# A four-layer graph network on one core: source one-hots built by ScalarE, double-buffered strips, a rearranged start, and key comparisons in four pairs

## The chip, the cores and the metric

One core of a Trainium2 chip runs the kernel. The metric is the device time of one execution in microseconds (us). A core has TensorE (matrix products, PE in the rows), VectorE (DVE), ScalarE (ACT), GpSimd (POOL), and SyncE (SP), which here only issues DMAs.

## The reference, cut to what matters

There are 3125 nodes with 256 features and 53125 edges (`src`, `dst`, sorted by `dst`). Four layers follow each other, each with a residual and a layer norm:

```
x = _layernorm(x + _L0_gnn_ref(x, edge_attr_64, src, dst, ...))   # attention: score from Q[dst], K[src] and an edge MLP; softmax per dst; sum of V[src]
x = _layernorm(x + _L1_gnn_ref(x, edge_index, edge_weight, W, b)) # two hops of msg = segment_sum(norm * h[src], dst)
x = _layernorm(x + _L2_gnn_ref(x, edge_weight1, W, b, src, dst))  # agg = segment_sum(feat[src] * eweight, dst)
x = _layernorm(x + _L3_gnn_ref(x, W, b, src, dst))                # three hops of h = segment_sum(h[src], dst), no edge weights
```

Every hop gathers one row per edge by `src` and sums the rows per `dst`.

## The kernel before, in words

Each engine runs its own program; semaphores order them. Nodes are padded to 25 blocks of 128 (`NB`), edges to 52 groups (`NG`) of 8 tiles of 128.

**The start.** For each of 25 blocks SyncE loads a block of the transposed `x` (`load_xt`, two slots `xst`), TensorE makes Q, K and V (`qkv`, line 1157, 12 matmuls), ScalarE copies them to `qkv_out` (line 829, two buffers), and SyncE stores them to `q_table` and `kv_table` (lines 517 and 518). SyncE's queue is in program order: the first blocks' loads, 28 loads of constants, then block by block a load, two stores, one block of plain `x` (line 521) and `free_qkv`, which waits for the landing of an earlier block's stores and lets ScalarE reuse its buffer. VectorE meanwhile checks the edge lists and then adds a bias to all of `x_rows` (line 2058). After the last block SyncE writes a mask to DRAM (lines 620 to 622), and GpSimd begins to gather.

**Seven passes.** The value pass (attention) is first. GCN1, GCN2 and SAGE (`GROUPED`) follow: GpSimd gathers one tile's 128 rows with each indirect DMA (line 795, 416 a pass), VectorE makes weighted one-hots of `dst` (`prepare`, line 1846), TensorE multiplies the two per group (`group_sums`, line 1336), VectorE adds the sums to a window of `acc` (`add_sums`, line 1937). Three iterations behind, a finished block goes through `stage_block`, `turn_rows`, `rows_step`, `product` and `norm_step` and is stored as a row of the next pass's table. The last three passes (SG1 to SG3) need no gathers: they multiply by a dense matrix of edge counts (line 1525).

**Strips.** That matrix is built inside GCN2 and SAGE (`BUILDS`), two calls per iteration of two groups. A call of `strip_onehots` on VectorE makes 8 one-hots of the source's low digits (`oh_src`, line 2051, 128 columns each) and 8 of a key of source block and destination (`oh_key`, line 2054, 400 columns each: the "row of key comparisons"). `strip` on TensorE (line 1414) multiplies them, `strip_copy` on ScalarE (line 1006) copies the counts out, and `store_counts` on SyncE writes them. There is one buffer for `oh_key` and `oh_src`, so each call first waits for the strip before (`strip_done`). The loop body is `both` on VectorE and `late` on TensorE and ScalarE. `Fori` is a loop on the engine; an `i` range in Python is unrolled.

## Time and profile before

| | |
|---|---|
| median of 3 executions | 3160.42 us (3157.69 to 3172.73) |
| the profiled execution: its time / its span | 3165.2 / 3163.4 us |
| busy share of the span: PE, DVE, ACT, POOL | 75%, 63%, 26%, 54% |
| granted TensorE clock, mean | 0.884 of full speed |
| PE's last stage, line 1525 (dense passes) | 19% of the span on the chain that ended last |

The span runs from the first to the last recorded instruction. A row of the trace has a start, a duration, the engine and line, what is written and read, and in brackets the idle time of the engine before it and what ended it. Durations of neighbours on one engine overlap: an instruction's record ends when its last write is in, and the next has begun by then.

### The profile page before, as it was taken

Reading aid. Unit: us, or ns where it says so; the run is one execution under the profiler, and the core shown is the slowest. Engines: PE = TensorE matmul, PEld = TensorE weight load, DVE = VectorE, ACT = ScalarE, POOL = GpSimd, SP = SyncE. Lnnn points to the kernel's source line nnn. Section 1 sums busy time; section 2 is a strip of 40 time slices with the busy share of each in tenths; the row PEclk is TensorE's granted clock in tenths of the full one; section 3 lists DMA queues with packets and bytes.
Section 4 is the critical chain, followed back from the end, with each engine's and each line's share of the span. In section 5 each row is a group of like instructions: output and inputs, shape, how many; then the busy total and the mean of one; then the engine's idle time right before and its main releaser. Section 6 shows DMA issues by size and latency. Waiting matters only on the chain. (4 is left out here: it accounts for less than half of the span.)

```text
span 3163.4 us, 64227 instructions
## 1 busy us (share of the span) xinstructions
PE 2384.6 (75%) x17807; PEld 1866.7 (59%) x17807; DVE 1980.2 (63%) x6068; ACT 816.6 (26%) x1912; POOL 1697.8 (54%) x1779
## 2 busy tenths in 40 slices
PE   7788888888455566556666665677777799999998
PEld 5445444444355555545545554556665578888887
DVE  3488888887655555567887886788888731111222
ACT  3467777676000000001111111111111321111100
POOL 0477666662477777767777774777777400000000
PEclk9899999999678877888888787898888889999999
DMA  6798777873233333334344442343333222232332
GB/s 207 226 273 260 237 237 236 243 234 109 70 109 109 109 111 109 109 95 122 121 124 126 125 125 77 121 123 122 107 118 120 97 83 101 96 104 99 109 119 89
DMA packets 186026, 435.96 MB, mean 138 GB/s; under 512 B 43251, under 2 KB 89705, under 8 KB 185961
## 3 DMA queue, kind: packets, MB, share of 16 engines
q0 software_dynamic: 93184, 272.74, 29.0%
q1 hardware_dynamic: 89178, 159.17, 15.5%
q10 hardware_dynamic: 3600, 3.28, 0.3%
q8 instruction: 30, 0.49, 0.1%
q14 instruction: 34, 0.28, 0.0%
HBM read 390.51 MB, written 44.51 MB: 138 GB/s over the span
## 5 line engine op out<-in xcount | busy, mean ns | idle before, releaser
L795 POOL DMA_INDIRECT gath<-h_table,idx_slot x1248 | 1241.7, 995 | 371.3 <-issue 343.1
L1336 PE MATMUL banks<-onehot,gath 128*128 128x128 f32 x4992 | 755.5, 318 | 341.2 <-DMA gath<-h_table,idx_slot 313.1
L1336 PEld LDWEIGHTS banks<-onehot,gath 128*128 128x128 f32 x4992 | 724.7, 230 | 387.7 <-DMA gath<-h_table,idx_slot 293.7
L1525 PE MATMUL banks<-gath,misc 128*128 128x256 bf16 x1875 | 515.4, 275 | 0.0
L1525 PE MATMUL banks<-acc,misc 128*128 128x256 bf16 x2500 | 418.0, 276 | 8.3 <-DVE gath L2186 3.2
L1414 PE MATMUL banks<-gath 128*128 128x400 bf16 x832 | 214.0, 416 | 241.5 <-DVE gath L2054 241.3
L1006 ACT ACTIVATE misc<-banks 128x400 f32 (+1 forms) x208 | 93.4, 501 | 856.6 <-PE banks L1414 856.6
L2054 DVE TENSOR_SCALAR gath<-w_qkv 128x400 bf16<-128x400 f32 x832 | 293.0, 423 | 0.0
L1414 PEld LDWEIGHTS banks<-gath 128*128 128x128 bf16 x832 | 89.8, 116 | 343.4 <-DVE gath L2054 267.9
L1525 PEld LDWEIGHTS banks<-acc,misc 128*128 128x128 bf16 x2500 | 243.5, 98 | 48.6 <-DVE gath L2186 13.6
L793 POOL DMA_INDIRECT rh<-kv_table,idx_slot x208 | 215.4, 1035 | 100.1 <-issue 53.8
L793 POOL DMA_INDIRECT gath<-kv_table,idx_slot x208 | 213.4, 1026 | 95.8 <-issue 57.8
L1846 DVE TENSOR_SCALAR onehot<-iota_f,rel,ew_pad 128x128 f32<-128x128 f32 x832 | 225.2, 359 | 36.0 <-DVE x_rows L2029 18.6
L1937 DVE TENSOR_TENSOR acc<-acc,banks 128x256 f32 x156 | 64.8, 415 | 238.1 <-PE banks L1336 223.3
L1975 DVE SCALAR_TENSOR_TENSOR x_rows<-banks,node,x_rows 128x256 f32 (+1 forms) x50 | 24.2, 484 | 296.6 <-ACTq L1134 296.6
L1525 PE MATMUL banks<-rh,misc 128*128 128x256 bf16 x1250 | 204.7, 273 | 0.0
L1525 PEld LDWEIGHTS banks<-gath,misc 128*128 128x128 bf16 x1875 | 185.0, 99 | 22.9
L2051 DVE TENSOR_SCALAR gath<-iota_f,src_lo 128x128 bf16<-128x128 f32 x832 | 176.7, 301 | 0.2 <-issue 0.2
L1240 PE MATMUL banks<-w_qkv,w 64*128 64x512 f32 x424 | 154.5, 662 | 28.7 <-ACT onehot L888 13.6
L888 ACT ACTIVATE onehot<-banks,b1c 128x512 f32<-128x512 f32 x212 | 133.1, 678 | 13.9 <-PE banks L1240 13.9
L1525 PEld LDWEIGHTS banks<-rh,misc 128*128 128x128 bf16 x1250 | 122.3, 98 | 14.1
L1860 DVE TENSOR_REDUCE rh<-prod 128x32 f32<-128x1024 f32 x104 | 126.9, 1220 | 3.6
(235 smaller groups left out, 3219.9 us busy)
## 6 DMA issues: line engine op xcount, KB each, us to landing
misc<-counts SPq DMA_DIRECT2D x75, 800.0 KB, 4.2
counts<-misc SPq DMA_DIRECT2D x26, 800.0 KB
gath<-h_table,idx_slot POOLq DMA_INDIRECT x1248
rh<-in_dst_rows SPq DMA_DIRECT2D x106, 128.0 KB
w_qkv<-in_ef_t SPq DMA_DIRECT2D x106, 128.0 KB
q_win<-q_table SPq DMA_DIRECT2D x210, 64.0 KB
rh<-mask_dram SPq DMA_DIRECT2D x424, 8.0 KB
kv_table<-onehot SPq DMA_DIRECT2D x25, 256.0 KB, 2.2
```

Of the source, the lines that this page charges most:

```text
L793: pool.indirect_dma_start(ring[m][:, t, :], None, source, row_index).then_inc(ring_in[m][t // HALF], 16)
L795: pool.indirect_dma_start(row_slot[:, k, t, :], None, source, row_index).then_inc(gath_done[k][t // HALF], 16)
L888: nc.scalar.activation(hid[:, u, :], banks[:, HID_BANK + half, :], ACT.Relu, bias=b1c[:, c:c + 1]).then_inc(hid_evac, 1)
L1006: last = nc.scalar.activation(c_build[:, :, bass.ds(at + j * KW, KW)], banks[:, bank, 0:SC].rearrange("p (c n) -> p c n", n=KW), ACT.Copy)
L1240: nc.tensor.matmul(banks[:, HID_BANK + half, :], w1[half * FE:(half + 1) * FE, c * P:(c + 1) * P], ef[half * FE:(half + 1) * FE, k, :], st ...
L1336: last = nc.tensor.matmul(banks[:, 3 * k + c, 0:P], row_slot[:, k, t, c * P:(c + 1) * P], onehot[:, k, t, :], start=(t == 0), stop=(t == T ...
L1414: last = nc.tensor.matmul(banks[:, bank, 0:SC], oh_src[:, j * ST + t, :], oh_key[:, j * ST + t, :], start=(t == 0), stop=(t == ST - 1))
L1525: last = nc.tensor.matmul(banks[:, slot, 0:D], c_slot[:, slot, c, :], parts[n % 2][j][:, c, :], start=(c == 0 and j == 0), stop=(c == NB - ...
L1846: last = nc.vector.tensor_scalar(onehot[:, k, t, :], iota_f[:, :], r, w[:, bass.ds(g * TG + t, 1)], ALU.is_equal, ALU.mult)
L1860: V.tensor_reduce(s_ring[:, at:at + HALF * HEADS], prod_half.rearrange("p t (h d) -> p (t h) d", h=HEADS), AX.X, ALU.add).then_inc(red_don ...
L2051: V.tensor_scalar(oh_src[:, j * ST + t, :], iota_f[:, :], src_lo[:, bass.ds(tile0[j] + t, 1)], None, ALU.is_equal)
L2054: last = V.tensor_scalar(oh_key[:, t, :], key_iota, key_tile[:, k, t:t + 1], None, ALU.is_equal)
```

## The change

Five things change. (1) `oh_src` is no longer made by VectorE but by ScalarE, in `src_onehots`: 8 Abs of 128x128 and 2 Relu of 128x512 a call. (2) `oh_key` and `oh_src` have two buffers each, `strip` runs half an iteration later on TensorE, `strip_copy` and `src_onehots` are placed anew in ScalarE's loop, and the waits on `strip_done` are for the strip two calls back. (3) After each second key comparison of a row but the last, VectorE waits for its own last one (`key_pair`). (4) SAGE builds strips in 24 of its 26 iterations. (5) At the start there are four slots for the transposed `x`; the constants' loads are split into 13 that VectorE and GpSimd wait for at first and 15 more, with blocks' loads and stores between them; the mask, the first edge features and destination rows are issued before the last block's end; and the bias is added to 20 blocks early and to 5 late.

```diff
--- before.py
+++ after.py
...
-        oh_key = upper[:, 0:ST * SC].bitcast(BF16).rearrange("p (t n) -> p t n", t=2 * ST)
-        oh_src = upper[:, ST * SC:ST * SC + ST * P].bitcast(BF16).rearrange("p (t n) -> p t n", t=2 * ST)
+        oh_key = [upper[:, k * ST * SC:(k + 1) * ST * SC].bitcast(BF16).rearrange("p (t n) -> p t n", t=2 * ST) for k in range(2)]
+        src_slots = [upper[:, 2 * ST * SC + j * ST * P // 2:2 * ST * SC + (j + 1) * ST * P // 2] for j in range(3)] + [prod_flat[:, 3 * D:4 * D]]
+        oh_src = [[t.bitcast(BF16).rearrange("p (t n) -> p t n", t=ST) for t in src_slots[2 * k:2 * k + 2]] for k in range(2)]
...
+        N_LOADS = 13
+        N_LATER = 15
...
+        def strip_iterations(q):
+
+            return NG // 2 if q == PASS_GCN2 else 2 * (NB - NG // 4)
...
-                sp.wait_ge(qkv_done, b + 1)
+                wait(sp, qkv_done, b - XT + 3 if not isinstance(b, int) or b >= XT else 0)
...
-            load_xt(0, 0)
-            load_xt(1, 1)
+            for b in range(XT):
+                load_xt(b, b)
...
-            load_xt(2, 0)
-            store_qkv(0, 0)
...
+            for n, (dst, src) in enumerate(loads + later):
+                sp.dma_start(dst, src).then_inc(loaded if n < N_LOADS else later_in, 16)
+                if n == 9:
+                    load_xt(XT, 0)
+                    store_qkv(0, 0)
+                elif n == 17:
+                    load_xt(XT + 1, 1)
+                    store_qkv(1, 1)
+                    free_qkv(0, 0)
...
+            load_xt(XT + 2, 2)
+            store_qkv(2, 0)
+            load_x(0, x_in)
+            load_x(1, x_in)
+            free_qkv(1, 0)
...
+            with sp.Fori(1, (NB - XT) // XT) as i:
+                for k in range(XT):
+                    load_xt(i * XT + (k + XT), k)
+                    store_qkv(i * XT + k, k % 2)
+                    load_x(i * XT + k, x_in)
+                    free_qkv((k + 1) % 2, i * (XT // 2) + ((k + 1) // 2 - 1))
...
+                if b == NB - 1:
...
+                if b == NB - 2:
+                    sp.wait_ge(mask_made, 2)
+                    sp.dma_start(mask_dram[0, 2 * P:2 * P + EP].rearrange("(p j) -> p j", p=P), mask_run).then_inc(mask_stored, 16)
...
+            sp.wait_ge(mask_stored, 48)
+            sp.sem_inc(qkv_free, 2)
...
+                    if first:
+                        load_q(g, (0, 1))
...
+                def src_onehots(q, i, k):
+
+                    n = BUILDS.index(q) * NG
+                    calls = i * 2 + (n + k)
+                    tile0 = [act.value_load(tile0_i[0:1, bass.ds(calls * 2 + j, 1)], min_val=0, max_val=NT - ST) for j in range(2)]
+                    wait(act, strip_done, calls)
+                    for j in range(2):
+                        for t in range(ST):
+                            last = nc.scalar.activation(oh_src[k][j][:, t, :], iota_f[:, :], ACT.Abs, scale=-1.0,
+                                                        bias=src_lo[:, bass.ds(tile0[j] + t, 1)])
+                    last.then_inc(src_far, 1)
+                    act.wait_ge(src_far, calls + 1)
+                    for j in range(2):
+                        last = nc.scalar.activation(oh_src[k][j], oh_src[k][j], ACT.Relu, scale=-1.0, bias=ONE)
+                    last.then_inc(src_ready, 1)
...
-                        if q in BUILDS:
+                        if q in BUILDS and (not static or i <= last_strips):
+                            strip_copy(q, i - 1, 1)
+                        if q in BUILDS and (not static or i < last_strips):
+                            src_onehots(q, i, 1)
+                        turn_block(q, b)
+                        roots(q, b)
+                        if q in BUILDS and (not static or i < last_strips):
                             strip_copy(q, i, 0)
-                        turn_block(q, b)
-                        if q in BUILDS:
-                            strip_copy(q, i, 1)
-                        finish_block(q, b)
+                        finish_rows(q, b)
                         if q == PASS_SAGE and not (isinstance(b, int) and b == 0):
                             keep_y(b - 1)
-
+                        if q in BUILDS and (not static or i + 1 < last_strips):
+                            src_onehots(q, i + 1, 0)
...
+                    if last_strips == NG // 2:
+                        strip_copy(q, NG // 2 - 1, 1)
...
+                    pe.wait_ge(src_ready, i * 2 + (n + k + 1))
...
                         turn_rows(q, b)
-                        if q in BUILDS:
-                            strip(q, i, 0)
+                        if q in BUILDS and (not static or i <= last_strips):
+                            strip(q, i - 1, 1)
                         group_sums(q, i * 2 + 1, 1, i)
                         turn_back(q, b)
                         product(q, b)
-                        if q in BUILDS:
-                            strip(q, i, 1)
-
+                        if q in BUILDS and (not static or i < last_strips):
+                            strip(q, i, 0)
...
+                    if last_strips == NG // 2:
+                        strip(q, NG // 2 - 1, 1)
...
+            dve.wait_ge(later_in, 16 * N_LATER)
...
+            dve.wait_ge(x_in, 16 * EARLY)
+            link(V.tensor_tensor(x_rows[:, 0:EARLY, :], x_rows[:, 0:EARLY, :], bias[:, 0, :].unsqueeze(1).to_broadcast([P, EARLY, D]), ALU.add))
...
-                    dve.wait_ge(strip_done, s + 1)
+                    wait(dve, strip_done, s)
...
                     last.then_inc(key_done, 1)
-                    for j in range(2):
-                        for t in range(ST):
-                            V.tensor_scalar(oh_src[:, j * ST + t, :], iota_f[:, :], src_lo[:, bass.ds(tile0[j] + t, 1)], None, ALU.is_equal)
                     dve.wait_ge(key_done, s + 1)
                     for t in range(2 * ST):
-                        last = V.tensor_scalar(oh_key[:, t, :], key_iota, key_tile[:, k, t:t + 1], None, ALU.is_equal)
+                        last = V.tensor_scalar(oh_key[k][:, t, :], key_iota, key_tile[:, k, t:t + 1], None, ALU.is_equal)
+                        if t % 2 and t < 2 * ST - 1:
+                            last.then_inc(key_pair, 1)
+                            dve.wait_ge(key_pair, s * (ST - 1) + (t // 2 + 1))
                     last.then_inc(oh_strip, 1)
...
-                dve.wait_ge(b2_loaded, 16 * NB + 16)
-                link(V.tensor_tensor(x_rows[:, :, :], x_rows[:, :, :], bias[:, 0, :].unsqueeze(1).to_broadcast([P, NB, D]), ALU.add))
+                dve.wait_ge(x_late, 16 * (NB - EARLY))
+                link(V.tensor_tensor(x_rows[:, EARLY:NB, :], x_rows[:, EARLY:NB, :],
...
+                        builds = q in BUILDS and (not isinstance(i, int) or i < last_strips)
                         prepare(q, i * 2 + 1, 1, i)
-                        if q in BUILDS:
+                        if builds:
                             strip_onehots(q, i, 0)
                         add_sums(q, i * 2, 0)
                         rows_step(q, b)
```

**The start on SyncE.** These are DMAs of SyncE's queue from the end of the constants' loads on (`bias<-in_L_b` and `b2b<-in_b` are constants, `prod<-in_x_t` is a block of transposed `x`, `q_table` and `kv_table` a block's stores). Before:

```order
L510 DMA bias<-in_bo 128x256
L510 DMA bias<-in_L_b 128x256 x3
L511 DMA b2b<-in_b 128x8
L486 DMA prod<-in_x_t 128x2x128
L517 DMA q_table<-onehot 128x256
L518 DMA kv_table<-onehot 128x512
```

And now, from the tenth constant on:

```order
L541 DMA chunk_i<-in_chunk_base 128x53
L499 DMA prod<-in_x_t 128x2x128
L530 DMA q_table<-onehot 128x256
L531 DMA kv_table<-onehot 128x512
L541 DMA gath<-in_strip_first 128x106
L541 DMA w<-in_W 128x2x8
L541 DMA bias<-in_L_b 128x256
L541 DMA b2c<-in_b_t 128x1
L541 DMA w<-in_W 64x256 x2
L541 DMA b1c<-in_b_t 128x2
L541 DMA ew_pad<-in_ew_t 128x416
L499 DMA prod<-in_x_t 128x2x128
```

Block 0's stores moved from behind 28 constants to behind 10, and the third and fourth blocks' loads, which had stood behind all of them or later, now stand ahead of the first.

**GCN2's loop on TensorE.** One iteration: `banks<-onehot,gath` are a group's sums, `stage` and `rows` are turns of a block, `w_lin,turned` its product, and the 128x400 matmuls are a strip. Before:

```order
L1336 MATMUL banks<-onehot,gath 128x128 x16
L1352 REGISTER_ALU
L1370 MATMUL banks<-ident,stage 128x128 x2
L1409 REGISTER_ALU
L1414 MATMUL banks<-gath 128x400 x8
L1328 REGISTER_ALU
L1336 MATMUL banks<-onehot,gath 128x128 x16
L1375 REGISTER_ALU
L1377 MATMUL banks<-ident,rows 128x128 x2
L1400 MATMUL banks<-w_lin,turned 128x256 x2
L1409 REGISTER_ALU
L1414 MATMUL banks<-gath 128x400 x8
```

And now:

```order
L1433 REGISTER_ALU
L1451 MATMUL banks<-ident,stage 128x128 x2
L1490 ISA
L1496 MATMUL banks<-gath 128x400 x4
L1496 MATMUL banks<-gath,prod 128x400 x4
L1409 REGISTER_ALU
L1417 MATMUL banks<-onehot,gath 128x128 x16
L1456 REGISTER_ALU
L1458 MATMUL banks<-ident,rows 128x128 x2
L1481 MATMUL banks<-w_lin,turned 128x256 x2
L1490 REGISTER_ALU
L1496 MATMUL banks<-gath 128x400 x8
```

The places hold strips of other calls now: the first is the second strip of the iteration before (one of its source tiles lies in `prod`), the last is the first strip of this iteration.

**A row of key comparisons on VectorE** now, with its waits (`w_qkv` holds the keys); before, the eight stood in one run behind eight 128-column comparisons, and only the first waited:

```order
L2151 TENSOR_SCALAR gath<-w_qkv 128x400 [waits key_done]
L2151 TENSOR_SCALAR gath<-w_qkv 128x400
L2154 ISA
L2151 TENSOR_SCALAR gath<-w_qkv 128x400 [waits key_pair]
L2151 TENSOR_SCALAR gath<-w_qkv 128x400
L2154 REGISTER_ALU
L2151 TENSOR_SCALAR gath<-w_qkv 128x400 [waits key_pair]
L2151 TENSOR_SCALAR gath<-w_qkv 128x400
L2154 REGISTER_ALU
L2151 TENSOR_SCALAR gath<-w_qkv 128x400 [waits key_pair]
L2151 TENSOR_SCALAR gath<-w_qkv 128x400
```

The row is cut in four pairs; the wait itself is not an instruction of VectorE's pipeline.

## Rows read from the trace of the kernel before

**Rows 1.** Busy time by stage: start:end, length, each engine's busy us.

```profile
0.00:112.00 112.00, 74.94 (x305) 59.05 (x307) 38.88 (x88) 37.30 (x40) 3.84 (x8) 0.90 0.63 200
818.80:1347.30 528.50, 312.12 (x2102) 290.45 (x2102) 310.08 (x1358) 37.44 (x92) 405.63 (x442) 0.79 0.37 109
1363.00:1913.10 550.10, 353.18 (x2211) 286.49 (x2212) 438.07 (x1562) 76.01 (x189) 427.16 (x442) 0.83 0.40 122
1913.10:1944.10 31.00, 16.00 (x70) 10.24 (x68) 15.13 (x45) 5.58 (x15) 0.20 (x1) 0.67 0.12 43
1944.10:2492.60 548.50, 387.60 (x2390) 319.15 (x2391) 437.33 (x1564) 86.92 (x232) 425.60 (x442) 0.86 0.39 117
```

**Rows 2.** Gathers of GCN1, GCN2, SAGE: busy us, mean ns, idle before.

```profile
L795 POOL DMA_INDIRECT gath<-h_table,idx_slot x416 | 400.2, 962 | 123.8 <-issue 112.0 <-PE banks L1336 6.7 <-POOL idx_slot L789 4.1
L795 POOL DMA_INDIRECT gath<-h_table,idx_slot x416 | 421.6, 1013 | 123.8 <-issue 115.4 <-POOL idx_slot L789 4.1 <-PE banks L1336 3.3
L795 POOL DMA_INDIRECT gath<-h_table,idx_slot x416 | 420.0, 1010 | 123.8 <-issue 115.7 <-POOL idx_slot L789 4.1 <-PE banks L1336 3.0
```

**Rows 3.** The start in order of time: start us, us, engine, line.

```profile
31.02 0.81 ACT L829 ACTIVATE onehot<-banks 128x768 f32<-128x768 f32 x1
...
61.23 11.25 PE L1157 MATMUL banks<-w_qkv,prod 128*128 128x256 f32 x48 [1.10 <-DMA prod<-in_x_t]
...
95.56 0.81 ACT L829 ACTIVATE onehot<-banks 128x768 f32<-128x768 f32 x1 [1.72 <-SPq L525]
...
97.68 0.81 ACT L829 ACTIVATE onehot<-banks 128x768 f32<-128x768 f32 x1 [1.31 <-SPq L525]
...
104.15 6.83 DVE L2058 TENSOR_TENSOR x_rows<-x_rows,bias 128x6400 f32<-128x6400 f32 x1 [4.18 <-DMA x_rows<-in_x]
105.52 0.34 SPq L620 DMA_DIRECT2D mask_dram<-gath  x1
...
107.83 3.21 POOL L807 COPY idx_slot<-src_i 128x16 int32<-128x16 int32 x1 [83.44 <-DMA mask_dram<-gath]
...
112.00 1.14 POOL L793 DMA_INDIRECT gath<-kv_table,idx_slot  x1 [0.96 <-POOL idx_slot L807]
```

**Rows 4.** GpSimd and VectorE round a long gather of GCN2.

```profile
1622.05 2.79 DVE L2054 TENSOR_SCALAR gath<-w_qkv 128x400 bf16<-128x400 f32 x8
...
1622.47 3.18 POOL L795 DMA_INDIRECT gath<-h_table,idx_slot  x1 [0.30 <-issue]
...
1624.75 0.42 DVE L1937 TENSOR_TENSOR acc<-acc,banks 128x256 f32 x1
...
1625.08 0.42 DVE L2005 TENSOR_TENSOR ysum<-banks,pre_b 128x256 f32<-128x256 f32 x1
1625.53 0.43 DVE L2006 BATCH_NORM_STATS2 stats<-ysum 128x6 f32<-128x256 f32 x1
```

**Rows 5.** First and last of 13 long gathers, and one under an ordinary row.

```profile
1413.15 3.07 POOL L795 DMA_INDIRECT gath<-h_table,idx_slot  x1 [0.30 <-issue]
...
2394.78 2.06 POOL L795 DMA_INDIRECT gath<-h_table,idx_slot  x1 [0.31 <-issue]
...
1580.83 1.04 POOL L795 DMA_INDIRECT gath<-h_table,idx_slot  x1 [0.30 <-issue]
```

**Rows 6.** Ends of GCN2 and of SAGE, in order of time.

```profile
1915.59 4.16 PE L1336 MATMUL banks<-onehot,gath 128*128 128x128 f32 x32
...
1924.97 0.42 ACT L989 ACTIVATE tab_row<-x_rows 128x256 f32 x1 [0.83 <-DVE x_rows L2029]
...
2494.25 4.92 PE L1336 MATMUL banks<-onehot,gath 128*128 128x128 f32 x32
...
2503.17 0.29 ACT L919 ACTIVATE std<-mv,eps 128x1 f32<-128x1 f32 x1
```

**Rows 7.** ScalarE's one-hots in the value pass: ns min/median/max.

```profile
L872 ACT ACTIVATE rh<-iota_f,strip_rel x106: 384/387/403, 123.9 to 771.3; 128x128 f32<-128x128 f32 x106
L877 ACT ACTIVATE rh<-rh,den_floor x53: 721/722/723, 111.1 to 760.0; 128x512 f32<-128x512 f32 x53
```

More of the change, by code:

```diff
@@ L285, in gnn_program @@
         path_known = sem("path_known")
-        xt_in = [sem(f"xt_in{k}") for k in range(2)]
+        xt_in = [sem(f"xt_in{k}") for k in range(XT)]
         qkv_done = sem("qkv_done")
@@ L541, in _ @@
-            free_qkv((NB - 1) % 2, (NB - 1) // 2)
-            for b in range(NB - 3, NB):
-                load_x(b)
+            for n, (dst, src) in enumerate(loads + later):
[7 more added lines that the diff above has]
+                    free_qkv(0, 0)
@@ L1082, in windows_path @@
+                    for i in range(looped, NG // 2):
                         late(i)
```

180 lines of the change are left out of this document (113 added, 67 removed).

## The prediction

> **What bounds the kernel now.** I read the busy time by stage first [rows 1]. Up to 112.0 us nothing is gathered: GpSimd is busy for 3.84 us there. In GCN1, GCN2 and SAGE GpSimd shows 406 to 427 us busy of 528.5, 550.1 and 548.5, and looks like an engine with room. The view of its gathers corrects that [rows 2]: the idle time before 416 gathers is 123.8 us in all three passes alike, 0.30 us for each, though the three do different work on the other engines. A wait for TensorE or VectorE would differ from pass to pass; this is GpSimd's own step from one gather to the next. So in these passes GpSimd issues without a pause and sets the time, and TensorE (353 to 388 us busy) and VectorE (437 to 438 us) keep up with room in between. What differs is the mean of one gather: 962, 1013 and 1010 ns. The difference by 416 is 51 x 0.416 = 21.2 us for GCN2 and 48 x 0.416 = 20.0 us for SAGE, and the passes are 21.6 and 20.0 us longer than GCN1. All that GCN2 and SAGE lose against GCN1 is therefore the length of their gathers.
>
> Where it goes is seen in order of time [rows 4]. A gather that begins at 1622.47, 0.42 us into a row of eight key comparisons, takes 3.18 us. The row ends at 1624.84 and the gather at 1625.65, 0.81 us later, though two operations of VectorE on PSUM follow the row without a gap. GpSimd was held by the key comparisons, and not by VectorE being busy. Thirteen gathers of the two passes are like that: nine take 3.06 to 3.38 us and four 2.06 us; the first and the last are shown, with one of 1.04 us, which is what a gather under a row usually takes [rows 5]. Their excess over 1.04 us is 9 x 2.2 + 4 x 1.0 = 23.8 us. The remaining 41.2 - 23.8 = 17.4 us are about 0.1 us on each of the gathers under rows.
>
> The end of a pass is serial: 31.0 us from the end of GCN2's gathers to SAGE's first [rows 1].
>
> **The change part by part.**
>
> *The start.* ScalarE copies block 2 at 31.02 and block 24 at 97.68, 22 steps of 3.03 us [rows 3]. Block 2 is that late because its transposed `x` is issued behind 28 constants. In the new order block 1's stores stand behind 18 constants and block 2's load behind none. At about 0.48 us a DMA (an estimate from the 0.43 us of rows of this queue and its steps) block 2 is copied near 21 us, block 3 near 29 (it waits for `free_qkv` behind the last ten constants) and block 4 near 32. From there each block costs the slowest of two rounds. SyncE's is copy 0.81 + 1.72 us until the copy behind it may start = 2.53 us. TensorE's is 11.25 / 4 = 2.81 us a block when it does not wait. With loads four blocks ahead it need not wait, so 20 x 2.8 = 56 us put the last copy at 88, 9.7 us earlier.
>
> From the last copy (97.68) to the first gather (112.00) it is 14.3 us now [rows 3]. GpSimd's small copy there takes 3.21 us and ends at 111.04, just after VectorE's 6.83 us addition ends at 110.98; elsewhere it takes some 0.2 us. The addition moves ahead for 20 blocks; the 5 that remain cost 6.83 / 5 = 1.4 us, and part of these may still collide. I take 2.3 us back. The mask's write and its landing (105.52 to 107.83, 2.3 us) move ahead of the last block. Three loads of `x` there become one, and the two edge-feature loads come in: nearly even. SyncE's wait for the last store's landing stays, and now the waits for the stores and for the mask are one behind the other in the same place, which gives some more. I take 6.3 us for this part, bounds 3 and 8. Sum for the start: 16, bounds 11 (TensorE keeps waiting for half of its loads) and 20.
>
> By the Trainium skill, page "SBUF — State Buffer", section "Who interferes with whom", a VectorE instruction with two inputs in SBUF blocks a GpSimd instruction that reads SBUF until it ends; the addition and the 3.21 us copy are such a pair, and by that rule, the trace agrees, the copy falls to its own 0.2 us if nothing overlaps it.
>
> *The key comparisons.* Eight take 2.79 us where one lasts 0.42, so they start every (2.79 - 0.42) / 7 = 0.34 us and overlap. A VectorE operation that waits for the one before starts 0.03 us after its end: 1625.08 + 0.42 = 1625.50, then 1625.53 [rows 4]. A wait so costs 0.42 + 0.03 - 0.34 = 0.11 us, three a row 0.33 us, 100 rows 33 us of VectorE's time. Queued behind it are `add_sums`, `rows_step` and the next `prepare`. I cost it at nothing: VectorE idles 550.1 - 438.1 = 112 us of GCN2 [rows 1], each call also loses eight 128-column comparisons, and GpSimd does not wait for it. If that cover were gone the price would be the 33 us.
>
> What the waits buy: a held gather is let go at a pair's end, 0.34 + 0.42 = 0.76 us, not at the row's. 13 gathers held on average half a pair, 0.38, keep 5 of 23.8 us. That four shorter stretches catch more gathers than one is possible; doubling it costs 5 more. Of the 17.4 us of small lengthenings I take 2 to 3 back, for the source comparisons that are gone. Sum: GCN2 12, SAGE 9, together 21; bounds 8 (three times as many caught) and 35 (everything but a little gone).
>
> The skill has a rule against this. By the Trainium skill, page "VectorE: DVE Perf Modes", section "The DRAIN you can't avoid", the next operation does not start before the pipe is empty and a semaphore after each costs nothing extra; by it the waits would move nothing and open nothing. The trace differs: 0.34 us from start to start is less than the 0.42 us of one comparison. But it is a rival below.
>
> *Source one-hots on ScalarE.* 8 x 0.387 + 2 x 0.722 = 4.5 us a call at most [rows 7], 9.1 us an iteration of 550.1 / 26 = 21.2 us. ScalarE has 76.0 and 86.9 us busy in a pass, 2.9 and 3.3 us an iteration [rows 1]. Together 12.4 of 21.2 us. I cost it at nothing: the cover is GpSimd's 16 gathers, 20.6 us an iteration once the long ones are gone. In `late`, turns, roots and the table's row are queued behind these ten operations, and TensorE and VectorE wait for those. But a group's sums must only be ready two groups later.
>
> *Strips half an iteration later.* TensorE no longer waits for VectorE's row of the same iteration. In the loop this is worth nothing, since GpSimd does not wait for TensorE [rows 2]. At the ends of passes it is worth something. GCN2's last sums run from 1915.59 to 1919.75 although the last gather ended at 1913.10; SAGE's end at 2499.17 with the last gather's end at 2492.6 [rows 1, 6]. With the strip gone from ahead of them, half of the tiles can be summed before the last ones land: up to 2 us. The table's row at 1924.97 and the root at 2503.17 stand behind strip copies: 1 to 2 us. In SAGE's last two iterations there are no strips. I take 3 us for each end, bounds 1 and 5.
>
> *Fewer strips.* 100 calls instead of 104 and one store less: in the ends already counted.
>
> Sum: 16 + 21 + 6 = 43 us from the profiled execution's 3165.2: 3122. The median before is 4.8 us below that execution; I forecast in its terms, 3160.4 - 43 = 3117.
>
> **The rivals.**
>
> *The waits open nothing, or GpSimd is caught as often.* For it: the skill's rule above, and that most gathers under a row pass in 1.04 us with no gap at all, so a gap need not be what decides. Against it: the release at the row's end [rows 4]. The start and the ends remain, 22 us: 3138. 17 in 100.
>
> *VectorE no longer lengthens gathers at all.* For it: GCN1's 962 ns beside 310 us of VectorE. 41 + 22 = 63 us at the most, with a third of the small ones left about 57: 3103. 8 in 100.
>
> *ScalarE becomes the bound of GCN2 and SAGE (the slower side).* Between two `stage_block`s it must do 12.4 us of work, load two tile numbers a call, and wait in order for a turn, a product and two strips of TensorE. It decides when this round passes 20.6 us, that is when its waits pass 8.2 us. Every 0.1 us above is 5 us for 50 iterations; a round of 22 us makes the passes 50 x 0.8 = 40 us longer than now against 22 us won: 3178. Against it: that ScalarE idles 474 of 550 us today. 10 in 100 for a round somewhat above, half of it past the point where nothing is left.
>
> *The start brings nothing, since DMAs of blocks and constants compete:* 3133. 3 in 100.
>
> **How the numbers follow.** The forecast with its own range, 3106 to 3128, has 62 in 100. The range 3101 to 3138 takes in the second rival and the edge of the first, and leaves out the slower side. A measurement of this kernel tells 0.5%, 16 us, from no change. Faster by more: nearly all of the forecast, the two rivals at 3138 and 3103, and the start's: 88 in 100. Within: 7. Slower: 5.
>
> **What would show it.** The first gather at 96 us, block 24's copy at 88; TensorE's 12 matmuls of a block in 2.8 us without a wait for `x`. No gather in GCN2 and SAGE above 1.9 us, means near 985 ns, idle before them still 123.8 us. Key comparisons in pairs of 0.76 us with gaps of 0.03 us. ScalarE's busy time in GCN2 near 76 + 52 x 4 = 280 us. 28 us from GCN2's gathers to SAGE's. It would be wrong if the idle time before gathers grew (then ScalarE or TensorE is late), or if gathers of 1.3 to 1.8 us came in numbers.

## The result: 0.5% faster, where 1.4% was forecast

Before 3162.93 us (median of 20 executions, 3157.49 to 3175.05), after 3155.44 us (median of 20, 3120.82 to 3173.25); the ratio is 0.995 with a 95% interval of 0.9928 to 0.9971. The forecast was 3117 us with a range of 3101 to 3138. Of the 20 executions of the changed kernel six took 3120.8 to 3135.4 us and fourteen 3151.4 to 3173.3. The ratio leaves out the three longest of these twenty (3167.9, 3171.0 and 3173.3 us), which count as slow executions; with them the means give 0.996. The profiled one took 3158.75 us, with a span of 3156.6 us, so it shows the more frequent case.

Busy time by stage after the change, to be read against [rows 1]. The columns are start:end, length, and the busy us of TensorE, its weight loads, VectorE, ScalarE and GpSimd, then the granted clock. The stages are the start, GCN2, the turn to SAGE, and SAGE in two parts (3.3 us between the parts are in neither row).

```profile
0.00:94.80 94.80, 73.31 (x307) 59.74 (x307) 39.03 (x89) 37.72 (x42) 1.75 (x8) 0.94 0.76 233
...
1346.80:1880.20 533.40, 366.89 (x2216) 312.85 (x2217) 393.87 (x1157) 264.05 (x693) 410.50 (x442) 0.84 0.42 126
1880.20:1908.70 28.50, 15.92 (x66) 9.93 (x65) 13.69 (x33) 11.91 (x34) 0.19 (x1) 0.68 0.08 25
...
1908.70:2178.00 269.30, 189.11 (x1088) 154.86 (x1089) 183.97 (x539) 124.48 (x326) 204.09 (x221) 0.82 0.39 118
...
2181.30:2486.30 305.00, 230.14 (x1256) 183.98 (x1255) 194.50 (x577) 139.82 (x370) 205.19 (x221) 0.79 0.37 113
```

The start is 17.2 us shorter, GCN2 16.7 and the turn to SAGE 2.5. SAGE takes 577.6 us from the first gather to the end of the last, 29.1 more than before. The value pass is 1.8 us longer, GCN1 with the step behind it 0.8 shorter, and the end, from SAGE's last gather on, 0.5 us shorter. Together this is -6.8 us, and the spans differ by 3163.4 - 3156.6 = 6.8.

Gathers of GCN2 and of the two parts of SAGE after the change (busy us, mean ns, idle before and what ended it), against [rows 2]:

```profile
L834 POOL DMA_INDIRECT gath<-h_table,idx_slot x416 | 404.7, 973 | 123.8 <-issue 116.9 <-POOL idx_slot L828 4.1 <-PE banks L1417 1.8
```

```profile
L834 POOL DMA_INDIRECT gath<-h_table,idx_slot x208 | 202.1, 972 | 66.1 <-issue 56.4 <-PE banks L1417 6.7 <-POOL idx_slot L828 2.1
```

```profile
L834 POOL DMA_INDIRECT gath<-h_table,idx_slot x208 | 202.5, 974 | 102.2 <-PE banks L1417 50.8 <-issue 49.4 <-POOL idx_slot L828 2.0
```

A gather takes 973 ns on average in all three, none over 1.21 us; the long ones of [rows 4] and [rows 5] are gone in SAGE too. What grew is the idle time in SAGE's second part, where GpSimd now waits for TensorE's group sums (L1417) to free a buffer. Sixteen gathers, one iteration, take 20.5 us up to 2134 us of the trace, then 23.5, and 23.9 from 2158 on to near the end.

The cause can be read in one round of ScalarE and TensorE, that is one iteration of `late`. A short round first: ScalarE's strip copy (L1061), the end of the stage (L985), the other strip copy, the turn (L994) and the next round's strip copy.

```profile
2064.67 0.90 ACT L1061 ACTIVATE misc<-banks 128x400 f32 x2 [1.59 <-PE banks L1496]
...
2070.51 0.40 ACT L985 ACTIVATE stage<-acc 128x256 f32 x1
2074.22 0.90 ACT L1061 ACTIVATE misc<-banks 128x400 f32 x2 [3.31 <-PE banks L1496]
...
2079.52 0.57 ACT L994 ACTIVATE prod<-banks 128x512 f32<-128x512 f32 x1
...
2085.31 0.90 ACT L1061 ACTIVATE misc<-banks 128x400 f32 x2 [1.44 <-PE banks L1496]
```

And TensorE beside it: its transposes after the stage, with the matmuls behind them, and the product after the turn.

```profile
2071.04 0.43 PE L1464 MATMUL banks<-ident,prod 128*128 128x128 f32 x2 [3.11 <-ACT stage L985]
...
2071.53 1.03 PE L1448 MATMUL banks<-w_lin,stage 128*128 128x256 f32 x4
...
2080.23 2.07 PE L1481 MATMUL banks<-w_lin,prod 128*128 128x256 f32 x4 [2.75 <-ACT prod L994]
```

Each waits for the other, twice a round. ScalarE's two legs (strip copy, source one-hots, and then stage or turn) take 6.24 and 5.87 us, 12.11 together. TensorE's two legs (its matmuls, then the strip that ScalarE copies) take 3.31 and 5.22 us, 8.53 together. The sum is 20.64 us, where 16 gathers take 20.5 (20.3 to 20.8). So the round has no slack even when it is short. TensorE's last wait for a gather before SAGE's end is at 2014 us; from there on it waits for ScalarE alone, and it cannot catch up with GpSimd again. The same in SAGE's second part:

```profile
2262.11 0.90 ACT L1061 ACTIVATE misc<-banks 128x400 f32 x2 [4.95 <-PE banks L1496]
...
2267.41 0.57 ACT L994 ACTIVATE prod<-banks 128x512 f32<-128x512 f32 x1
...
2274.80 0.90 ACT L1061 ACTIVATE misc<-banks 128x400 f32 x2 [3.05 <-PE banks L1496]
...
2280.64 0.40 ACT L985 ACTIVATE stage<-acc 128x256 f32 x1
2286.00 0.90 ACT L1061 ACTIVATE misc<-banks 128x400 f32 x2 [4.96 <-PE banks L1496]
```

```profile
2281.17 0.68 PE L1464 MATMUL banks<-ident,prod 128*128 128x128 f32 x2 [3.11 <-ACT stage L985]
...
2282.08 1.91 PE L1448 MATMUL banks<-w_lin,stage 128*128 128x256 f32 x4
```

And the strip of eight matmuls, in the short round and in the long one:

```profile
2083.49 1.52 PE L1496 MATMUL banks<-gath 128*128 128x400 bf16 x8
...
2271.68 2.82 PE L1496 MATMUL banks<-gath 128*128 128x400 bf16 x8
```

ScalarE's legs are again 5.87 + 6.24 = 12.11 us. TensorE's are 6.82 + 4.96 = 11.78, because most of the same matmuls take longer: the four of L1448 1.91 us instead of 1.03, the strip 2.82 instead of 1.52. They run at the lower of TensorE's two clocks, 1.2 and not 2.4 GHz. (The four behind the turn, L1481, take 2.07 us in both rounds.) The round is 23.89 us, and GpSimd waits for it. There is no slack in it either: each time TensorE starts 0.13 us after ScalarE is done, and ScalarE as soon as the strip is.

GCN2 has the same two source steps and was spared, since its round is shorter: its blocks need neither the product of the stage (L1448) nor the second product (L1470). From one stage to the next it takes 18.93 us here, under the 20.5 of the gathers, and from 1368 to 1878 us TensorE waits for gathers above all.

```profile
1712.77 0.40 ACT L985 ACTIVATE stage<-acc 128x256 f32 x1
...
1731.70 0.40 ACT L985 ACTIVATE stage<-acc 128x256 f32 x1
```

```profile
PE banks L1417 <- DMA gath<-h_table,idx_slot: 105.0, 37, 4.7
```

The start in the trace of after, against [rows 3]: block 24's copy, the first write of the mask, the addition for five blocks, GpSimd's small copy, the first gather.

```profile
86.77 0.38 SPq L580 DMA_DIRECT2D mask_dram<-gath  x1
86.81 0.81 ACT L868 ACTIVATE onehot<-banks 128x768 f32<-128x768 f32 x1 [1.49 <-SPq L538]
...
92.32 1.49 DVE L2158 TENSOR_TENSOR x_rows<-x_rows,bias 128x1280 f32<-128x1280 f32 x1 [3.16 <-DMA x_rows<-in_x]
...
92.75 1.12 POOL L846 COPY idx_slot<-src_i 128x16 int32<-128x16 int32 x1 [73.43 <-SPq L588]
...
94.84 1.14 POOL L832 DMA_INDIRECT gath<-kv_table,idx_slot  x1 [0.97 <-POOL idx_slot L846]
```

### The profile page after: what moved, and what is told of

Its sections match the earlier page's. It is cut to its first block and busy times, and to the rows that moved or that the text cites. A ratio compares the mean times of both kernels' runs of the same rounds, so it can differ in the third digit from the quotient of the medians.

```text
span 3156.6 us, 64934 instructions
## 1 busy us (share of the span) xinstructions
PE 2436.0 (77%) x17775; PEld 1918.3 (61%) x17775; DVE 1873.8 (59%) x5197; ACT 1190.2 (38%) x2905; POOL 1662.8 (53%) x1779
## 5 line engine op out<-in xcount | busy, mean ns | idle before, releaser
L834 POOL DMA_INDIRECT gath<-h_table,idx_slot x1248 | 1208.1, 968 | 415.8 <-issue 334.9
L1417 PE MATMUL banks<-onehot,gath 128*128 128x128 f32 x4992 | 770.2, 322 | 390.3 <-DMA gath<-h_table,idx_slot 362.5
L1417 PEld LDWEIGHTS banks<-onehot,gath 128*128 128x128 f32 x4992 | 733.3, 233 | 435.3 <-DMA gath<-h_table,idx_slot 328.8
L2151 DVE TENSOR_SCALAR gath<-w_qkv 128x400 bf16<-128x400 f32 x800 | 338.3, 464 | 14.3 <-DVE w_qkv L2146 0.2
L1045 ACT ACTIVATE gath<-iota_f,src_lo 128x128 bf16<-128x128 f32 x600 | 186.2, 388 | 61.2 <-issue 61.1
L1061 ACT ACTIVATE misc<-banks 128x400 f32 (+1 forms) x200 | 89.7, 500 | 294.5 <-PE banks L1496 293.6
L1621 PEld LDWEIGHTS banks<-gath,misc 128*128 128x128 bf16 x1875 | 185.0, 99 | 22.7
L958 ACT ACTIVATE std<-mv,eps 128x1 f32<-128x1 f32 x75 | 22.1, 294 | 350.3 <-DVE mv L2108 350.3
L1496 PE MATMUL banks<-gath 128*128 128x400 bf16 x600 | 151.2, 401 | 0.0
L1182 ACT ACTIVATE tab_row<-banks,node 128x256 f32<-128x256 f32 x50 | 23.7, 474 | 282.9 <-PE banks L1621 282.9
```

What stands on the lines that cost most here:

```text
L834: pool.indirect_dma_start(row_slot[:, k, t, :], None, source, row_index).then_inc(gath_done[k][t // HALF], 16)
L1045: last = nc.scalar.activation(oh_src[k][j][:, t, :], iota_f[:, :], ACT.Abs, scale=-1.0, bias=src_lo[:, bass.ds(tile0[j] + t, 1)])
L1061: last = nc.scalar.activation(c_build[:, :, bass.ds(at + j * KW, KW)], banks[:, bank, 0:SC].rearrange("p (c n) -> p c n", n=KW), ACT.Copy)
L1417: last = nc.tensor.matmul(banks[:, 3 * k + c, 0:P], row_slot[:, k, t, c * P:(c + 1) * P], onehot[:, k, t, :], start=(t == 0), stop=(t == T ...
L1496: last = nc.tensor.matmul(banks[:, bank, 0:SC], oh_src[k][j][:, t, :], oh_key[k][:, j * ST + t, :], start=(t == 0), stop=(t == ST - 1))
L1621: last = nc.tensor.matmul(banks[:, slot, 0:D], c_slot[:, slot, c, :], parts[n % 2][j][:, c, :], start=(c == 0 and j == 0), stop=(c == NB - ...
```

## The experiments

Four groups of runs, each compared with runs of the kernel before on the same chip; there its medians were 3169.5 to 3183.6 us, so the ratios are what is compared. The first four kernels of the table shared one group, the next four another, the next three a third, and one_wait was alone.

| kernel | median us | ratio | 95% interval |
|---|---|---|---|
| turn_first | 3194.34 | 1.003 | 1.0018 to 1.0042 |
| src_dve_sage | 3131.56 | 0.9837 | 0.9815 to 0.9859 |
| no_waits | 3161.06 | 0.9912 | 0.9882 to 0.9943 |
| before_waits | 3229.67 | 1.014 | 1.0113 to 1.0167 |
| after_again | 3161.26 | 0.9928 | 0.9899 to 0.9956 |
| src_in_waits | 3117.68 | 0.9817 | 0.9795 to 0.984 |
| src_in_waits_nw | 3115.45 | 0.9801 | 0.9778 to 0.9824 |
| half_src_sage | 3116.02 | 0.9809 | 0.9787 to 0.9832 |
| start_only | 3153.36 | 0.9937 | 0.9917 to 0.9958 |
| src_dve_both_nw | 3137.56 | 0.9885 | 0.9857 to 0.9912 |
| src_dve_both | 3167.26 | 0.9981 | 0.9964 to 0.9997 |
| one_wait | 3117.18 | 0.9836 | 0.9823 to 0.985 |

**turn_first.**

```diff
-                            src_onehots(q, i, 1)
                         turn_block(q, b)
                         roots(q, b)
+                            src_onehots(q, i, 1)
```

> The changed kernel, with one edit on ScalarE: in each late iteration of GCN2 and SAGE the turn and the roots of a block stand ahead of the source one-hots of the second strip, not behind them. ScalarE's work stays the same, to the instruction. Theory (ScalarE's queue holds TensorE up: the chain from the stage of a block over its turn, product and strips is longer than the 20.6 us of 16 gathers): the turn comes some 4 us earlier, the round falls under 20.6 us, SAGE's gathers end about 540 us after the first instead of 578.6, and the kernel takes 3115 to 3125 us in all runs. Rival one (VectorE is late because of its own waits): no change, 3155 us. Rival two (TensorE's clock falls in SAGE for a reason of its own): no change, SAGE still shows a stretch of 1.48 us a gather.

It got slower, against my theory as I had put it. SAGE's gathers took 591 us, and GCN2's 543. TensorE's and ScalarE's waits in SAGE from 2141 to 2524 (total us, times, longest):

```profile
PE banks L1464 <- ACT stage L985: 126.5, 16, 8.3
```

```profile
ACT misc L1061 <- PE banks L1496: 94.2, 16, 5.9
ACT std L958 <- DVE mv L2108: 88.7, 16, 5.8
```

TensorE no longer waits for the turn, but 7.9 us a round for the next block's stage. The source step had only moved to another place of the same round, now behind the root, for which ScalarE idles 5.5 us until VectorE has summed the product. So it isn't the turn's delay that counts, but everything ScalarE does between two things that it is waited for. Since no instruction was added here, this also speaks against ScalarE's load as such: the order alone moved the time.

**src_dve_sage.**

```diff
 def src_onehots(q, i, k):
+    if q == PASS_SAGE:
+        return
...
+                    if q == PASS_SAGE:
+                        for j in range(2):
+                            for t in range(ST):
+                                last = V.tensor_scalar(oh_src[k][j][:, t, :], iota_f[:, :], src_lo[:, bass.ds(tile0[j] + t, 1)], None, ALU.is_equal)
+                        last.then_inc(src_ready, 1)
```

> The changed kernel, with the source one-hots of SAGE made by VectorE, ahead of its key comparisons, as before; in GCN2 ScalarE still makes them. Double buffers, the waits between key comparisons and the order of strips stay. Theory (ScalarE's queue is the bound of SAGE): ScalarE's round loses 9 us, SAGE's gathers take 535 to 545 us, the kernel 3115 to 3125 us. Rival one (VectorE is late): VectorE gets about 4 us more an iteration, SAGE is as long as in the changed kernel or longer, 3155 us or above. Rival two (TensorE's clock by itself): 3155 us.

SAGE's gathers took 548 us instead of 578, and no execution lay above 3134.3. With the source step off ScalarE the steady 23.9 us rounds are gone; both rivals had this kernel at 3155 us or above. The total misses 3115 to 3125, but that range was in absolute time, and on this chip the kernel before took 3183.55 us. The gathers miss my 535 to 545 us, as their mean is 986 ns and GpSimd waits for TensorE towards the end here too (14.7 us):

```profile
L834 POOL DMA_INDIRECT gath<-h_table,idx_slot x416 | 410.2, 986 | 133.2 <-issue 113.3 <-PE banks L1418 14.7 <-POOL idx_slot L828 4.1
```

**no_waits.**

```diff
-                        if t % 2 and t < 2 * ST - 1:
-                            last.then_inc(key_pair, 1)
-                            dve.wait_ge(key_pair, s * (ST - 1) + (t // 2 + 1))
```

> The changed kernel without VectorE's three waits for its own last operation in a row of key comparisons. If the waits are what shortened the gathers of GCN2, their mean goes back from 973 towards 1010 ns, gathers of 3 us return, and GCN2's gathers take 545 to 550 us instead of 534. If instead the source one-hots' leaving VectorE did it, GCN2 stays at 534 to 540 us. SAGE: by the theory that ScalarE's round is the bound there, it stays near 570 us, and the total is 3155 to 3170 us; by the rival that VectorE's waits make it late, SAGE falls to 548 us and the total to 3125 to 3140 us.

Gathers of GCN2 and of SAGE without the waits:

```profile
L834 POOL DMA_INDIRECT gath<-h_table,idx_slot x416 | 404.1, 971 | 123.7 <-issue 114.1 <-PE banks L1417 4.6 <-POOL idx_slot L828 4.1
```

```profile
L834 POOL DMA_INDIRECT gath<-h_table,idx_slot x416 | 403.9, 971 | 171.4 <-issue 104.5 <-PE banks L1417 61.8 <-POOL idx_slot L828 4.1
```

Nothing comes back: 971 ns, the longest gather 1.18 us. In the changed kernel the waits do nothing for the gathers, to which the prediction gave all but 2 to 3 us of GCN2's 12. And SAGE is as long as with them, 580 us, so that they are not what makes it long either. The double buffers and the later strips are still in this kernel; src_dve_both_nw, below, tells them from the missing source comparisons.

**before_waits.** The same three lines put into the kernel before.

> The kernel before, with nothing but the three waits in each row of key comparisons. If the waits alone let the held gathers go, GCN2 and SAGE each lose 10 to 16 us: 3130 to 3143 us. If they open nothing by themselves (the double buffers or the missing source comparisons did it), 3160 us or, with 33 us of waits on the path, more. ScalarE's round is that of before, so no theory expects a slow SAGE.

1.4% slower, where 1% faster was expected. Gathers of GCN2, and what TensorE waits for from 1570 to 1949:

```profile
L796 POOL DMA_INDIRECT gath<-h_table,idx_slot x416 | 409.9, 985 | 172.6 <-issue 109.2 <-PE banks L1337 58.3 <-POOL idx_slot L790 4.1
```

```profile
PE banks L1415 <- DVE gath L2055: 136.9, 32, 7.5
```

Here the waits do free the gathers: 985 ns instead of 1013, and none above 1.6 us. But TensorE's strips wait 4.3 us each for the key row of the same iteration, and GpSimd waits 58.3 us for TensorE in GCN2. A gain of 12 us in gathers is paid with 49 us of idle time (172.6 - 123.8). The row of eight is also longer than I had worked out, as one of the changed kernel shows:

```profile
1506.45 3.46 DVE L2151 TENSOR_SCALAR gath<-w_qkv 128x400 bf16<-128x400 f32 x8
```

Without waits such a row takes 2.79 us [rows 4]. That is 3.46 - 2.79 = 0.67 us for three waits, 0.22 us each, twice my 0.11.

**after_again.** The changed kernel unchanged, in the second group of runs.

> The changed kernel as it is, on the same chip as the other three. Expected: 0.3 to 0.7% faster than before, with most runs in the longer group and some 35 us below it.

It came as expected, at the edge of the range (0.7% faster): ten of twelve executions at 3158 to 3167 us, one at 3120.2, one at 3142.9.

**src_in_waits.** Each source step stands where ScalarE would wait anyway.

```diff
                         stage_block(q, b)
+                            src_onehots(q, i, 0)
                             strip_copy(q, i - 1, 1)
-                            src_onehots(q, i, 1)
                         turn_block(q, b)
+                            src_onehots(q, i, 1)
                         roots(q, b)
...
-                            src_onehots(q, i + 1, 0)
```

> The changed kernel with the same work on every engine, in another order on ScalarE: the source one-hots of a first strip stand behind the stage of the block (where ScalarE waited 3.3 to 5.0 us for a strip of TensorE), those of a second strip behind the turn and ahead of the root (where it waited 3.5 us for VectorE). Theory (the round from ScalarE to TensorE and back is a closed chain, 20.5 us at the higher and 23.7 us at the lower clock, and both source steps of 3.8 us lie in it): they now lie beside TensorE's work, the round falls to 13 to 16 us, GpSimd's 20.6 us decide again, SAGE's gathers take 535 to 545 us as GCN2's do, and the kernel is 1.3 to 2% faster than before in all runs, with none at the longer times. Rival (ScalarE's 12.2 us of work are the matter, or TensorE's clock falls by itself): as the changed kernel, SAGE 575 us.

This settles it. The work is the same to the instruction, and the kernel takes 3116.2 to 3122.6 us in all executions. From 2181.3 to 2437 the changed kernel and this one:

```profile
2181.30:2437.00 255.70, 191.26 (x1023) 151.08 (x1022) 166.78 (x490) 123.08 (x325) 169.98 (x184) 0.79 0.35 107
```

```profile
2181.30:2437.00 255.70, 191.31 (x1207) 163.52 (x1206) 185.56 (x550) 130.61 (x345) 196.34 (x213) 0.92 0.42 128
```

In the same stretch TensorE is busy for as long, but gets through 1207 matmuls instead of 1023, at a granted clock of 0.92 instead of 0.79. What it waits for has changed over to the gathers, and GpSimd's idle time in SAGE is its own step again:

```profile
PE banks L1416 <- DMA gath<-h_table,idx_slot: 64.4, 38, 4.0
```

```profile
L834 POOL DMA_INDIRECT gath<-h_table,idx_slot x416 | 402.4, 967 | 123.7 <-issue 117.8 <-POOL idx_slot L828 4.1 <-POOL idx_slot L846 1.0
```

**src_in_waits_nw.** The same without the three waits.

> As src_in_waits, and without VectorE's three waits in a row of key comparisons. If the waits did nothing once the source comparisons had left VectorE (as in no_waits, where GCN2's gathers had a mean of 972 ns and none above 1.2 us), the gathers and the total are those of src_in_waits, within 0.3%. If the waits do cost something where VectorE is late, it is a little faster; if they do keep gathers short in SAGE, slower by up to 10 us.

0.9801 against 0.9817, with intervals that overlap: the waits are worth nothing here and cost nothing that can be told.

**half_src_sage.**

```diff
-                    for j in range(2):
+                    for j in range(2 if q == PASS_GCN2 else 1):
```

> The changed kernel, which in SAGE makes only the source one-hots of the first of two tiles of a strip (the others stay as GCN2 left them, so SAGE's counts are not those of the reference); order, waits and TensorE's work are the same. ScalarE's step falls from 3.8 to about 1.9 us, a round by 3.8 us. Theory (both steps lie in the closed chain): the round falls from 20.5 to 16.7 us at the higher clock and from 23.7 to 19.9 us at the lower, both under 20.6 us; SAGE takes 535 to 545 us and the kernel is 1.3 to 2% faster than before in all runs. If TensorE's clock fell by itself and made SAGE slow through TensorE's own work, SAGE would stay at 570 us or more.

This kernel leaves out half of SAGE's source one-hots. 0.9809, all executions at 3110 to 3119.5 us, SAGE's gathers in 533 us. With the order of the changed kernel, 3.8 us less in the round are enough. It is the length of the round that decides, and its size fits: 20.64 - 3.8 = 16.8 and 23.89 - 3.8 = 20.1 us, less than 20.5 at either clock.

**start_only.** The kernel before with part (5) of the change alone.

> The kernel before with the new start alone (loads of x four blocks ahead, constants in two parts, the addition for the first blocks early, the mask written earlier); strips, buffers, one-hots and waits are those of before. By the trace of the changed kernel, whose first gather began 17.2 us earlier, it is 15 to 18 us faster than before, the passes unchanged, with gathers of 3 us in GCN2 and SAGE.

0.9937, 20 us with an interval of 13 to 26, and the first gather at 95.1 us. So the changed kernel, with 0.995 and 0.9928 on two other chips, gains on the whole no more, as far as can be told, than its start alone. Its gathers are those of before, 18 of them above 2 us. (The kernel before had 13; in how many a gather is caught differs from one execution to the next.)

```profile
L825 POOL DMA_INDIRECT gath<-h_table,idx_slot x416 | 422.4, 1015 | 124.6 <-issue 116.8 <-POOL idx_slot L819 4.1 <-PE banks L1371 2.7
```

**src_dve_both_nw.** The changed kernel, all source one-hots on VectorE as in src_dve_sage, but for both passes, and no waits.

> The changed kernel with the source one-hots of both passes made by VectorE and without its waits between key comparisons: what is left is the start, double buffers and the strips half an iteration later. If the source comparisons ahead of the key comparisons are what held gathers, the mean of GCN2's gathers is 1010 ns again and gathers of 3 us return; if the double buffers and the new order are what freed them, the mean stays near 975 ns. Total: before less the start and the ends, 22 us, that is 0.7% faster, in the first case, 40 us in the second.

The long gathers are back, so neither the double buffers nor the later strips had freed them. SAGE's gathers, and one key row (L2157) of GCN2 with the source comparisons ahead of it (L2153) and the gather that it held:

```profile
L834 POOL DMA_INDIRECT gath<-h_table,idx_slot x416 | 428.1, 1029 | 123.8 <-issue 116.9 <-POOL idx_slot L828 4.1 <-PE banks L1418 1.8
```

```profile
1357.56 0.97 DVE L2153 TENSOR_SCALAR prod<-iota_f,src_lo 128x128 bf16<-128x128 f32 x4
1358.27 3.08 POOL L834 DMA_INDIRECT gath<-h_table,idx_slot  x1 [0.30 <-issue]
1358.45 2.78 DVE L2157 TENSOR_SCALAR gath<-w_qkv 128x400 bf16<-128x400 f32 x8
```

The gather begins while the last source comparison runs, and ends at 1361.35, 0.12 us behind the key row. In this kernel 115 gathers of the two passes begin between 0.74 us before and 0.86 us after the start of a key row; 20 of them take 2.05 to 3.64 us (the expectation of one_wait, below, counts 17), the other 95 and all that begin later under the row at most 1.21 us. In no_waits key rows of the same 2.79 us hold none of the 206 gathers that begin under them, at any distance from their start. So neither a comparison nor a row of eight holds a gather by itself; only the row of eight that follows the source row without a pause does, and only about one in six of those near the joint. What picks these is open.

**src_dve_both.** The same with the three waits.

> The same with the waits: they are the only thing that could free the gathers here. In the kernel before the waits brought the mean to 985 ns and no gather above 1.6 us, and cost 46 us, since TensorE waited 4.5 us a strip for VectorE's row of the same iteration. Here strips come half an iteration later. If that cover holds, means are 985 ns and the kernel is 10 us faster than without the waits; if VectorE's longer round (some 3.5 us an iteration more than the kernel with ScalarE's one-hots) closes a chain here too, GpSimd waits for TensorE and it is slower.

```profile
L834 POOL DMA_INDIRECT gath<-h_table,idx_slot x416 | 409.1, 984 | 143.6 <-issue 110.1 <-PE banks L1418 28.4 <-POOL idx_slot L828 4.1
```

Gathers of 984 ns as expected, but GpSimd waits for TensorE, and the kernel is 1% slower than without the waits. I take it that the half iteration of cover is not enough for three waits and the source row on VectorE; no run takes this apart.

**one_wait.** src_dve_both_nw with a single wait, at the joint of the two rows.

```diff
                         last.then_inc(src_ready, 1)
+                        dve.wait_ge(src_ready, s + 1)
                     dve.wait_ge(key_done, s + 1)
```

> src_dve_both_nw (source one-hots of both passes on VectorE, no waits between key comparisons) with one wait more in a call: VectorE waits for its last source comparison before the first key comparison. In src_dve_both_nw all 17 gathers held for 2.05 to 3.37 us began within 0.85 us of the start of a key row that follows eight source comparisons; where no source comparisons stand ahead, none of 224 gathers under key rows is held. If it is the joint of the two rows that catches them, one wait frees them: means near 975 to 985 ns, no gather above 1.6 us, GpSimd's idle 124 us a pass, total 15 to 25 us less than src_dve_both_nw. If it is the length of VectorE's unbroken row of key comparisons, they stay: mean 1000 to 1030 ns, total as src_dve_both_nw.

A source row, a key row, and the gathers of GCN2:

```profile
1505.40 1.65 DVE L2153 TENSOR_SCALAR gath<-iota_f,src_lo 128x128 bf16<-128x128 f32 x8
1507.09 2.79 DVE L2158 TENSOR_SCALAR gath<-w_qkv 128x400 bf16<-128x400 f32 x8
```

```profile
L834 POOL DMA_INDIRECT gath<-h_table,idx_slot x416 | 407.3, 979 | 123.7 <-issue 116.8 <-POOL idx_slot L828 4.1 <-PE banks L1418 1.8
```

A gap of 0.04 us (1507.09 against 1505.40 + 1.65) leaves no gather held: the longest of the 832 in GCN2 and SAGE is 1.12 us. At 3117.18 us and a ratio of 0.9836 this is as fast as src_in_waits (0.9817), with all one-hots on VectorE. Both beat the kernel before and the changed one.

## Why the prediction was wrong, point by point

**What bounds the kernel.** Right for the kernel before: wherever GpSimd's idle time stayed at its own 124 us a pass, the pass followed the mean of one gather (532.1 us at 967 ns, 550.1 us at 1013). It held no longer where that idle time grew, in SAGE after the change.

**The start.** Right. 16 us forecast, 17.2 measured; block 24's copy at 86.8 us (forecast 88), the first gather at 94.84 (96), 8.0 us between them where 14.3 - 6.3 = 8.0 was worked out. GpSimd's copy still shows 1.12 us, beside an addition of 1.49. By the Trainium skill, page "SBUF — State Buffer", section "Who interferes with whom", such an addition blocks a GpSimd read while it runs; the trace agrees, since the copy ends at 93.87 and the addition at 93.81. So the collision that I had allowed for was still there, and the sum held with it.

**The key comparisons.** This step failed too. GCN2's size was near, 16.7 against 12, but its cause was not the one I gave. I gave 9 to 10 us of the 12 to the waits and 2 to 3 to the missing source comparisons. That the size came out near was luck. no_waits and src_dve_both_nw show the reverse: the missing source comparisons bring all of it, the waits nothing more. My reading of [rows 4], that the row of key comparisons holds the gather, left out what stands ahead of that row. One wait cost 0.22 us, not 0.11; that was covered in the changed kernel, but in before_waits the cover was gone and the total 1.4% slower. By the Trainium skill, page "VectorE: DVE Perf Modes", section "The DRAIN you can't avoid", a semaphore after each of eight copies costs nothing extra; for these comparisons the trace differs, with 0.67 us for three.

**Source one-hots on ScalarE.** This is the step that failed and that made the forecast wrong: "I cost it at nothing: the cover is GpSimd's 16 gathers, 20.6 us an iteration once the long ones are gone." It cost SAGE 45 us. The work was sized somewhat too high (12.4 us busy a round against 264.05 / 26 = 10.2 in GCN2, and a source step 4.5 against 3.8 us). The condition was even written down, that ScalarE's waits must not pass 8.2 us. But I held against it that ScalarE idled 474 us of a pass, and did not add up what it would wait for. Those waits are TensorE's legs, 8.53 us at the higher clock and 11.78 at the lower, and without the two source steps ScalarE's legs would be 12.1 - 7.6 = 4.5 us. Idle time of an engine is no cover when it is spent waiting for the engine that is waiting for it. The sentence that "a group's sums must only be ready two groups later" bought a delay once, not in every round.

**The rival on the slower side** is what happened, in SAGE alone: it had 10 in 100, with its threshold right at 20.6 us. It did not tell SAGE's round from GCN2's, and only SAGE's passed the threshold. Its price was right: 3.3 us a round above 20.6 in 14 rounds are 46 us, and the SAGE of src_in_waits (532.1 us) is 45.5 us shorter than that of the changed kernel (577.6). What I gave too little chance is that a round at the threshold at one clock is far beyond it at the other.

**The ends.** 2.5 us at GCN2's end, near the 3. At SAGE's only 0.5, below the bound of 1. Part of it was won: the next root stood 8.4 us behind the last gather's end (2494.66 against 2486.3), where it was 10.6 [rows 1, 6]. But then three groups of matmuls of a later block ran at the lower clock, 5.9 us together; the same three of the block before took 1.03, 1.13 and 1.03, 3.2 us.

```profile
2503.05 1.92 PE L1448 MATMUL banks<-w_lin,stage 128*128 128x256 f32 x4
...
2505.66 2.08 PE L1481 MATMUL banks<-w_lin,prod 128*128 128x256 f32 x4 [0.69 <-ACT prod L994]
2507.53 1.91 PE L1470 MATMUL banks<-w_lin,prod 128*128 128x256 f32 x4
```

Without SAGE's long rounds the total would have come near the forecast or below it: src_in_waits, with a ratio of 0.9817 on its chip, is further down than the forecast's 3117 / 3160.4 = 0.986, and the six short executions of the changed kernel (3120.8 to 3135.4) lie within 19 us of it. But the gathers' share of that would have come from another cause than the one forecast.

**What stays open.** By their times six of the twenty executions had few long rounds or none; none of these was profiled. In the trace of the changed kernel TensorE's rounds from 2005 us on, counted from L1448 to L1448, take 22.7, 22.6, 20.8, 20.7, 22.7 and then 23.9 us; GpSimd, with buffers ahead of it, is slowed only from 2134 on (2111 and 2112 in after_again and no_waits). As even the short round is longer than 20.5 us, nothing takes TensorE back to waiting for gathers. But why the clock stays low isn't shown: TensorE's two waits for ScalarE are 3.11 and 2.75 us in the short round as in the long one. What starts it, and why the granted clock is 0.92 in src_in_waits, where TensorE also waits (for gathers, up to 4.0 us), was not tried.

## What to carry to other kernels

Before work is moved to an engine with much idle time, follow what it waits for: if it waits for an engine that in turn waits for it, add up both legs of the round, TensorE's at either clock, and compare the sum with the time of the true bound. Work put where the engine waits anyway (behind what others wait for, ahead of its own wait) is then free, as src_in_waits shows with the same instructions. And before a stall is treated by cutting up the operation that it ends with, try a single wait at the joint with what runs ahead of it.

## What the runs showed of the hardware that was not expected

A GpSimd gather that begins near the joint of two unbroken rows of VectorE comparisons (eight of 128x128, then eight of 128x400) can be held to the end of the second, 2.05 to 3.64 us instead of 0.95 to 1.2: 20 of 115 were in src_dve_both_nw. Under a row of the second kind alone (206 gathers), or with 0.04 us between the two, none was. The Trainium skill (page "SBUF — State Buffer", section "Who interferes with whom") has the shared port taken for one whole instruction at a time; here one comparison lasts 0.42 us and the hold lasts through all that are left of eight, so the measurement goes further than that. Whether that port is what holds the gather, no run shows.

Four matmuls of 128x256 took 1.03 us at the higher and 1.91 us at the lower clock. In a round in which two engines wait for each other the lower clock made 20.64 us into 23.89, for some 300 us on end, though TensorE never waited longer in it than 3.1 us.
